# SyncE's queue in the node loop of a graph layer: edge and x loads issued ahead of the stores of VectorE's late results

### What does this kernel compute?

```python
xn = _layernorm(x, axis=-1)
# message path: h = xn
edge_in = jnp.concatenate([h[row], h[col], edge_attr], axis=-1)
msg = jax.nn.relu(edge_in @ W1.T + b1) @ W2.T + b2
agg = jax.ops.segment_sum(msg, row, num_segments=h.shape[0])
gx = agg @ W_ih.T + b_ih
gh = h @ W_hh.T + b_hh          # and then the GRU gates
# linear attention: x = xn
qkv = x @ Wqkv
q = jax.nn.softmax(q, axis=-1) * SCALE
k = jax.nn.softmax(k, axis=2)
# x = x + gru + attention, then x = x + experts(layernorm(x))
```

### What does the change do?

Only SyncE's part of the node loop is written anew; the other engines' programs, the tiles and the semaphores stay. The same transfers are issued in another order. For turn i: load edges (first step of the turn); store qs and gh of tile 2i-1; store q and v of tile 2i; load edges (second step); store qs and gh of tile 2i; store xn of tiles 2i+2 and 2i+3 and load x of tiles 2i+4 and 2i+5; store q and v of tile 2i+1. The first four turns are taken out of the loop, since the first has no tile before it, and the last two stores follow after it.

```diff
--- before.py
+++ after.py
@@ -564,27 +564,51 @@
                     for h in range(2):
                         load_edges(sp, h, i)
 
-                def two_tiles(i, turn, steps):
+                def store_normed(i):
+
                     for j in range(2):
                         t = 2 * i + j
-                        if j < len(steps):
-                            load_edges(sp, steps[j] % 2, turn + steps[j] // 2)
-                        one = ds(t, 1)
                         sp.wait_ge(xn_ok, t + 3)
-                        sp.dma_start(s.xn_d[one].rearrange("t p f -> p (t f)"), xn[:, j, :]).then_inc(xn_st[j], 16)
+                        sp.dma_start(s.xn_d[ds(t, 1)].rearrange("t p f -> p (t f)"), xn[:, j, :]).then_inc(xn_st[j], 16)
                         sp.dma_start(xt[:, j, :], s.x_pad[ds(t + 2, 1)].rearrange("t p f -> p (t f)")).then_inc(xt_in[j], 16)
-                        sp.wait_ge(v_ok, t + 3)
-                        sp.dma_start(s.q_tiles[one].rearrange("t p f -> p (t f)"), qt[:, j, :]).then_inc(qv_st[j], 16)
-                        sp.dma_start(s.v_d[one].rearrange("t p f -> p (t f)"), vt[:, j, :]).then_inc(qv_st[j], 16)
-                        sp.wait_ge(qs_ok, t + 3)
-                        sp.dma_start(s.qs_d[one].rearrange("t p f -> p (t f)"), qs[:, j, :]).then_inc(qs_st[j], 16)
-                        sp.wait_ge(gh_ok, t + 3)
-                        sp.dma_start(s.gh_d[one].rearrange("t p f -> p (t f)"), gh[:, j, :]).then_inc(gh_st[j], 16)
-
-                with sp.Fori(0, FOUR) as k:
+
+                def store_late(t, j):
+
+                    one = ds(t, 1)
+                    sp.wait_ge(qs_ok, t + 3)
+                    sp.dma_start(s.qs_d[one].rearrange("t p f -> p (t f)"), qs[:, j, :]).then_inc(qs_st[j], 16)
+                    sp.wait_ge(gh_ok, t + 3)
+                    sp.dma_start(s.gh_d[one].rearrange("t p f -> p (t f)"), gh[:, j, :]).then_inc(gh_st[j], 16)
+
+                def store_early(t, j):
+
+                    one = ds(t, 1)
+                    sp.wait_ge(v_ok, t + 3)
+                    sp.dma_start(s.q_tiles[one].rearrange("t p f -> p (t f)"), qt[:, j, :]).then_inc(qv_st[j], 16)
+                    sp.dma_start(s.v_d[one].rearrange("t p f -> p (t f)"), vt[:, j, :]).then_inc(qv_st[j], 16)
+
+                def two_tiles(i, turn, steps, first, last):
+
+                    if len(steps) > 0:
+                        load_edges(sp, steps[0] % 2, turn + steps[0] // 2)
+                    if not first:
+                        store_late(2 * i - 1, 1)
+                    store_early(2 * i, 0)
+                    if len(steps) > 1:
+                        load_edges(sp, steps[1] % 2, turn + steps[1] // 2)
+                    store_late(2 * i, 0)
+                    if not last:
+                        store_normed(i + 1)
+                    store_early(2 * i + 1, 1)
+
+                store_normed(0)
+                for u in range(4):
+                    two_tiles(u, T_NODE, NODE_STEPS[u], u == 0, False)
+                with sp.Fori(1, FOUR) as k:
                     for u in range(4):
-                        two_tiles(4 * k + u, T_NODE + 3 * k, NODE_STEPS[u])
-                two_tiles(4 * FOUR, T_TAIL, (0, 1))
+                        two_tiles(4 * k + u, T_NODE + 3 * k, NODE_STEPS[u], False, False)
+                two_tiles(4 * FOUR, T_TAIL, (0, 1), False, True)
+                store_late(NT - 1, 1)
                 for j in range(2):
                     sp.wait_ge(qv_st[j], 16 * NT + 32)
                     sp.wait_ge(gh_st[j], 8 * NT + 16)
```

### Where does the old version spend its time?

One profiled execution on the slowest core, in us unless ns is written; L12 is line 12 of the kernel. 1 busy time (PEld: TensorE's weight loads), 2 busy tenths in 40 slices (PEclk: granted clock), 3 DMA queues, 4 the chain that ended last, 5 costly groups with the idle time before them and its releaser, 6 DMA issues. The chain is left out here.

```text
span 3560.4 us, 57200 instructions
## 1 busy us (share of the span) xinstructions
PE 2412.1 (68%) x12745; PEld 1784.0 (50%) x12746; DVE 2028.6 (57%) x4856; ACT 1196.9 (34%) x2703; POOL 1942.3 (55%) x1922
## 2 busy tenths in 40 slices
PE   2000367666653555499999999999899970888880
PEld 1000133333332433388888888888744470777770
DVE  8755644445551144466666666666556644455554
ACT  1000011111212343244444444444456620555540
POOL 1388655655557577677777777777600005222225
PEclk7555688888875666699999999999999955899995
DMA  5322244444443355355555555555654421322215
GB/s 189 108 61 59 85 138 140 145 142 139 140 135 108 108 173 169 110 154 159 158 158 159 158 156 155 158 158 158 141 112 133 133 96 63 102 65 80 73 44 152
DMA packets 438545, 451.76 MB, mean 127 GB/s; under 512 B 153193, under 2 KB 375199, under 8 KB 437297
## 3 DMA queue, kind: packets, MB, share of 16 engines
q1 hardware_dynamic: 361335, 255.29, 24.2%
q0 software_dynamic: 77136, 195.69, 19.1%
HBM read 309.72 MB, written 152.03 MB: 130 GB/s over the span
## 5 line engine op out<-in xcount | busy, mean ns | idle before, releaser
L522 POOL DMA_INDIRECT sorted_d<-ea,slot_i x830 | 870.7, 1049 | 451.3 <-issue 234.0
L1030 POOL DMA_INDIRECT qg<-q_tab,eb x880 | 845.2, 960 | 290.5 <-issue 223.3
L1162 DVE TENSOR_TENSOR big_s<-big_s,bank 128x257 f32 x880 | 369.7, 420 | 260.1 <-PE bank L1069 244.8
L1114 ACT ACTIVATE r_full<-hq 128x512 f32<-128x512 f32 x440 | 277.9, 632 | 606.3 <-DVE hq L1155 606.3
L1069 PE MATMUL bank<-r_full,onehots 128*128 128x257 f32 x1760 | 456.3, 381 | 2.0 <-ACT r_full L1114 1.9
L1059 PE MATMUL bank<-big_p,ohT 128*128 x1760 | 346.8, 279 | 0.0
L1056 PE MATMUL bank<-w1c_high,eaT 128*128 128x256 f32 x880 | 321.5, 365 | 0.0
L672 PE MATMUL bank<-fused_w,xnT 128*128 128x512 f32 x400 | 234.4, 740 | 126.5 <-ACT xnT L754 93.2
L1069 PEld LDWEIGHTS bank<-r_full,onehots 128*128 128x128 f32 x1760 | 301.8, 191 | 31.4 <-ACT r_full L1114 2.8
L1155 DVE TENSOR_TENSOR hq<-bank,qg 128x512 f32<-128x512 f32 x440 | 301.7, 686 | 14.6 <-DMA qg<-q_tab,eb 9.0
L1046 PE MATMUL bank<-ident_r,onehots 128*128 128x128 f32 x880 | 246.4, 344 | 86.3 <-DVE onehots L1147 84.5
(11 more groups left out here) (293 smaller groups left out, 5281.7 us busy)
## 6 DMA issues: line engine op xcount, KB each, us to landing
eb<-sorted_d SPq DMA_DIRECT2D x110, 520.0 KB, 4.5
ea<-in_edge_attr SPq DMA_DIRECT2D x83, 320.0 KB, 3.8
gh_d<-gh SPq DMA_DIRECT2D x50, 384.0 KB
ght<-gh_d SPq DMA_DIRECT2D x50, 384.0 KB, 3.1
incoming<-in_L_ffn_w SPq DMA_DIRECT2D x16, 1024.0 KB, 5.2
qg<-q_tab,eb POOLq DMA_INDIRECT x880
sorted_d<-ea,slot_i POOLq DMA_INDIRECT x830
xt<-x_pad SPq DMA_DIRECT2D x102, 128.0 KB, 3.0
```

Of the source, the lines that this page charges most:

```text
L522: g.indirect_dma_start(out=s.sorted_d, out_offset=OFF(ap=slot_i[:, h, j:j + 1], axis=0), in_=ea[:, h, j, :], in_offset=None).then_inc(scat ...
L1030: g.indirect_dma_start(out=qg[:, q, j, :], out_offset=None, in_=s.q_tab, in_offset=OFF(ap=eb[:, c, n % LOAD, j, AT_DST:AT_ROW].bitcast(I32 ...
L1114: nc.scalar.activation(r_full[:, n % 4, :, 0:H], hq[:, n % 4, :, :], ACT.Relu).then_inc(r_ok, 1)
L1162: v.tensor_tensor(rows, rows, s.bank[S_BANKS[n % 2][j]][:, 0:SW], ALU.add).then_inc(s_ok, 1)
```

### How fast was the old version?

| what | value |
|---|---|
| median of 3 executions | 3563.51 us (3560.26 to 3563.53) |
| the profiled execution's own time | 3562.13 us |
| span of its profile | 3560.4 us, 57200 instructions |
| granted TensorE clock, mean | 0.826 |
| busy | PE 2412.1 us (68%), DVE 2028.6 us (57%), POOL 1942.3 us (55%), ACT 1196.9 us (34%) |
| node loop: first to last product of L672 | 409.7 to 1034.3 us |
| edge loads (L503) | 83, of which 38 in the node loop; 3.8 us from issue to landing |
| x loads (L575 and L556, L626) | 102, 3.0 us from issue to landing |

### What happened to the run time?

The kernel now needs 4.2% less time.

The kernel after takes 3412.36 us (median of 4 executions, 3403.58 to 3419.79) against 3562.2 us (4 executions): ratio 0.9579, 95% interval 0.9554 to 0.9603, 150 us less (the 3563.51 us of the table above is the median of the first three of these). The profiled execution of after was the quickest of the four, 3403.58 us, so the two spans differ by a little more, 158.6 us.

A forecast was written before the change was run, and what follows sets the result against it. SyncE's order paced the 635 us loop; afterwards TensorE's work and copy wait (520 us), edge residue (to 530) and clock gain (15) give about 515, above GpSimd's 479 floor. 120 us off: 3444 us, range 3412 to 3487.

The forecast's parts named there:

- the order of SyncE's queue: Node loop before: x and edge loads issued only after stores of late results; VectorE stands 119 and 138 us.
- The price of the x wait by TensorE's 75 us: Node loop: late x loads delay the second xn and the transposes, losing TensorE 75 us; this wait should vanish.
- TensorE's 427 us stay, at much the same clock: Node loop after: TensorE's busy time remains 427 us, with the clock near 0.84.
- 93 us of wait for ScalarE: Node loop after: most of TensorE's 93 us wait for ScalarE's copy of the transposes stays; with its work, 520 us.
- The allowance of 15 us for the clock: Node loop after: a denser TensorE may win 15 us back through the clock of 0.84.
- The floor by GpSimd, 479 us for 380 scatters: Node loop: GpSimd's busy and issue time, 1.26 us per scatter, sets a floor of 479 us, already near.
- TensorE's sum of 515 us: Node loop after: TensorE's work and copy wait 520 us, edge residue to 530, less 15 for clock: about 515 us.
- 10 us left of the edge waits: Node loop after: edge loads issued some 5 us before VectorE wants them leave a residue of some 10 us.
- The risk, stores held behind an edge load: SyncE's queue: an edge load waiting for scatters holds stores, ScalarE and VectorE, 1 us or more per turn: 3590 us.
- What follows is only shifted: Everything behind the node loop: merely starts earlier.

### Why the time came out in the range, and why its sum was wrong

**What paced the loop before: right that it was the order of SyncE's queue, wrong about the path.** The prediction held that loads issued behind the stores of VectorE's late results set the pace. That is so. In the loop of before VectorE was busy 315 us and waited 257 us for loads, 572 of 635 us, and hardly ever for TensorE (once 5.8 us for a transpose, once 4.8 us for a product). The cycle is this: a tile's last result, the stores of it, the load behind the stores, its landing (medians in the loop: 3.4 us for x, 4.4 us for edges), the next tile. TensorE and GpSimd stood beside that cycle. With products added that kept TensorE busy 44 us longer the kernel of before took 3565.0 us beside 3561.7 us. With memsets added to GpSimd it took 3567.3 us, while the same memsets made the loop of after 95 us longer. One turn shows the cycle (start, us, engine, line):

```profile
805.56 0.33 SPq L580 DMA_DIRECT2D qs_d<-qs  x1
806.08 0.33 SPq L582 DMA_DIRECT2D gh_d<-gh  x1
...
807.19 0.35 SPq L575 DMA_DIRECT2D xt<-x_pad  x1
...
816.51 0.33 SPq L580 DMA_DIRECT2D qs_d<-qs  x1
817.05 0.33 SPq L582 DMA_DIRECT2D gh_d<-gh  x1
818.04 0.41 SPq L503 DMA_DIRECT2D ea<-in_edge_attr  x1
...
821.67 0.50 DVE L510 CAST ea<-ea 128x640 fp32r<-128x640 f32 x1 [5.18 <-DMA ea<-in_edge_attr]
```

The x load goes out 1.6 us after the store of qs, and VectorE makes the second xn at 810.10 us, after a wait of 4.16 us; the edge load goes out 1.5 us after the next store of qs, and VectorE waits 5.18 us for it.

**The price of the x wait by TensorE's 75 us: the wrong engine's row.** The prediction read what the late loads cost off TensorE's wait for xn, put that down to the x loads, and gave the edge loads no loss of TensorE's. The runs showed the edge loads to be the larger half. With the x loads alone ahead the kernel gained 59 us; with the edge loads alone ahead it gained 121 us, and there TensorE's wait for xn fell from 75 to 15.5 us although VectorE still waited 101 us for x. So the wait for xn was the place where TensorE met VectorE's delays, those for edges too, and not the price of the x loads. With the x loads alone ahead it vanished, and a part of it came back at another place: TensorE's wait for VectorE to release a bank grew from 33 to 51 us.

**"TensorE's 427 us stay, at much the same clock", with 93 us of wait for ScalarE: the term that was mis-sized.** The prediction took the loop after to be 427 us of TensorE's work and 93 us of its wait for ScalarE's copy of the transposes, 520 us, and with corrections 515 us of what had been 635. Measured were 484 us, in which TensorE had 392 us of work, 60 us of that wait and 24 us of wait for VectorE to release a bank, 476 us. The last of these stood in the trace of before and was left out of the sum without a reason:

```profile
PE bank L672 <- DVEq L866: 33.1, 20, 2.7
```

With it the same way of adding gives 548 us, still further off. The products with the fused weights took 668 ns on average instead of 740 ns, and that is most of the 35 us of work:

```profile
L672 PE MATMUL bank<-fused_w,xnT 128*128 128x512 f32 x400 | 234.4, 740 | 126.5 <-ACT xnT L754 93.2
```

```profile
L696 PE MATMUL bank<-fused_w,xnT 128*128 128x512 f32 x400 | 207.7, 668 | 84.4 <-ACT xnT L778 60.4
```

Single ones take 592 ns in stretches with a granted clock of 1.00 and up to 1223 ns where it is 0.50; over the loop the granted clock rose from 0.84 to 0.94. Before, TensorE stood 2.3 us for xn and 3.0 us for ScalarE's copy in the turn at 810 us; in the turn of after at 657 us it stood 2.9 us for the copy and not at all for xn. The allowance of 15 us for the clock should have been 35 us. The Trainium skill, "TensorE: Matmul & The Clock Gate", Part 1, gives two states of the clock gate, 1.2 and 2.4 GHz; the two durations here agree. TensorE's figures also moved with the pace of the loop: in a run with a third of the scatters taken out of the loop its work came down to 371 us and its wait for ScalarE to 45 us. So work and waits of an engine that does not set the pace, added up, gave no floor here.

**The floor by GpSimd, 479 us for 380 scatters: right, and it is the answer.** The main cause of the measured time is that VectorE no longer stood behind SyncE's stores for its loads, and that the loop then fell until GpSimd's scatters, 380 at 1.26 us each, filled it: busy and issue of GpSimd make 468 of the 484 us. With some 106 us of memsets and the steps around them added to GpSimd in the kernel after, the loop grew by 95 us; with 40 instead of 60 scatters in four turns it fell from 472 to 414 us. The prediction had the number, called it near, and put TensorE's sum of 515 us above it.

**The range: met by luck.** 120 us were forecast and 150 us came off. The measured 3412.36 us lie 0.36 us inside the low edge of the range of 3412 to 3487 us, and two of the four executions were below it. The direction and the cause of the old pace were forecast; the size of the gain was not.

**10 us left of the edge waits: wrong, and without cost.** The prediction left VectorE some 10 us of waits for edges; it waited 107.5 us. To a large part these are waits for GpSimd in another guise. SyncE stood 112 us at edge loads until the scatters of that half had landed, and VectorE's wait for edges moved with GpSimd's work: 204 us with the memsets added, 53 us with a third of the scatters taken out. The records of ten scatters end at 658.04 us in one turn, and SyncE's load into their half goes out at 660.98 us, 2.9 us later. The Trainium skill, "Perfetto Trace Analysis", Per-instruction lifecycle, DMA Instruction — SWDGE (GPSIMD), says that the profiler's end for a DMA of GpSimd is the end of generating its descriptors and not that of moving the data; the 2.9 us agree. From the load's issue it takes 3.8 us to landing (median in the loop) and then some 2 us for the rows. With the 2.9 us that is about 9 us by this estimate, and it fits into the other half's ten scatters, 12.65 us. So GpSimd hardly waited (22.8 us), and two halves are enough.

**The risk, stores held behind an edge load: happened, without harm.** The prediction's way to a slower kernel was an edge load that waits for its scatters and holds the stores behind it. The 112 us stood ahead of stores, up to 7.4 us at once, but no wait of ScalarE or VectorE for a free buffer shows in the loop; each result has two buffers.

**"What follows is only shifted": right within 6 us.** The products of the edge stage's sums took 1114.9 us after and 1114.8 us before. The stretch between the loop and them became 5.5 us shorter, and the cause of that stays open.

### What carries over to other kernels?

In an in-order issuing queue put a load ahead of every store that waits for a result later than the load's own condition; where a consumer's loop is nearly its busy time plus its waits for loads, and it hardly ever waits for its other producer, suspect that queue to be the pace. To price a removed wait, take the engine whose row closes the cycle, and check by a second engine's slack: adding known work to an engine (44 us to TensorE, some 100 us to GpSimd) tells in one run for each whether it has slack. Then look for the next floor in work that does not shrink with the change, as a count of transfers times the time that each holds its engine, and not in the waits of an engine that follows.

### What did the runs show of the hardware?

An indirect scatter of 128 rows of 520 bytes holds GpSimd for 0.96 us with 0.30 us between two of them, and this rate held when the loop's traffic went from 140 to 184 GB/s: a mean of 983 ns of busy time before and 980 ns after. The edge load's time from issue to landing did not grow either (medians in the loop of 4.4 us before and 3.8 us after). As the loop became shorter, TensorE's products became cheaper: in the loop of before, in that of after and in the one with fewer scatters, the same 1302 to 1304 products took 427, 392 and 371 us at a granted clock of 0.84, 0.94 and 0.98.
